# Routed experts: row transposes moved behind the up products, and silu ahead of the row copy

**Profile.** The page is one execution under the profiler, slowest core; times in us unless marked ns, Lnnn a source line. Parts: engine busy times, 40 slices in busy tenths (PEclk is TensorE's granted clock), DMA queues, the critical chain, the costliest instruction groups (busy, mean ns, idle before and its releaser), DMA issues.

```text
span 1889.9 us, 31894 instructions
## 1 busy us (share of the span) xinstructions
PE 1593.8 (84%) x11161; PEld 1019.0 (54%) x11162; DVE 1067.3 (56%) x1892; ACT 673.4 (36%) x1072; POOL 574.0 (30%) x534
## 2 busy tenths in 40 slices
PE   3425999999999999999999999988797788888840
PEld 1214666665666665676676676655454455555520
DVE  7867775874865865856767565443333333332336
ACT  3135434434434334434335333433232332222214
POOL 2222323322333332232232242032322232333327
PEclk9767999999999999999999999998888988998975
DMA  8002002013012021021011114234434444444456
GB/s 334 0 0 83 27 35 76 27 41 73 26 44 75 24 62 53 24 75 47 27 57 54 50 57 150 80 68 102 101 63 105 101 85 99 100 94 74 107 142 244
DMA packets 71295, 145.88 MB, mean 77 GB/s; under 512 B 17936, under 2 KB 17936, under 8 KB 69648
## 3 DMA queue, kind: packets, MB, share of 16 engines
q1 hardware_dynamic: 52416, 103.13, 16.7%
q0 software_dynamic: 18768, 41.24, 11.4%
HBM read 91.32 MB, written 53.02 MB: 76 GB/s over the span
## 4 chain that ended last, share of the span: by engine, by line
PE 60%; DVE 15%; issue 10%; DMA 10%; POOL 3%; ACT 2%; POOLq 0%; DVEq 0%; ACTq 0%; SPq 0%
PE bank L1020 15%; PE bank L1022 14%; PE bank L1021 14%; DMA work<-xn_rows,tok 8%; PE bank L1440 5%; PE bank L1442 4%; PE bank L1441 4%; DVE work L852 2%; DVE work L835 2%; PE bank L1029 2%; DVE work L1397 1%; DVE work L740 1%; PE bank L1449 1%; POOL ffn_rows L1283 1%; PE bank L1477 1%
## 5 line engine op out<-in xcount | busy, mean ns | idle before, releaser
L1020 PE MATMUL bank<-work,expert_w 128*128 128x256 f16 (+1 forms) x1792 | 533.6, 298 | 37.7 <-ACT expert_w L646 19.5
L1021 PE MATMUL bank<-work,expert_w 128*128 128x256 f16 (+1 forms) x1792 | 533.2, 298 | 0.0
L1022 PE MATMUL bank<-work,expert_w 128*128 128x256 f16 (+1 forms) x1792 | 533.0, 297 | 0.0
L1440 PE MATMUL bank<-expert_w,work 128*128 (+1 forms) x781 | 277.1, 355 | 15.7 <-issue 13.6
L1441 PE MATMUL bank<-expert_w,work 128*128 (+1 forms) x781 | 276.5, 354 | 0.0
L1442 PE MATMUL bank<-expert_w,work 128*128 (+1 forms) x781 | 276.4, 354 | 0.0
L1020 PEld LDWEIGHTS bank<-work,expert_w 128*128 128x128 f16 x1792 | 176.2, 98 | 117.5 <-issue 21.4
L1283 POOL DMA_INDIRECT ffn_rows<-work,tok x71 | 114.0, 1606 | 399.0 <-DVE work L1397 353.4
L1021 PEld LDWEIGHTS bank<-work,expert_w 128*128 128x128 f16 x1792 | 176.2, 98 | 77.3 <-issue 3.6
L1022 PEld LDWEIGHTS bank<-work,expert_w 128*128 128x128 f16 x1792 | 176.3, 98 | 64.0 <-issue 4.2
L1390 DVE COPY work<-bank 128x512 f16<-128x512 f16 x71 | 30.1, 425 | 239.0 <-PE bank L1477 239.0
(11 more groups left out here) (187 smaller groups left out, 2404.2 us busy)
## 6 DMA issues: line engine op xcount, KB each, us to landing
expert_w<-w_gate_up_in SPq DMA_DIRECT2D x32, 352.0 KB, 3.1
work<-w_gate_up_in SPq DMA_DIRECT2D x8, 1408.0 KB, 6.9
work<-x_in SPq DMA_DIRECT2D x8, 1024.0 KB, 7.3
x_rows<-work SPq DMA_DIRECT2D x8, 1024.0 KB, 4.3
xn_rows<-work SPq DMA_DIRECT2D x8, 1024.0 KB, 4.4
ffn_rows<-expert_w SPq DMA_DIRECT2D x32, 256.0 KB, 2.1
expert_w<-ffn_rows SPq DMA_DIRECT2D x8, 1024.0 KB, 6.8
expert_w<-w_down_main_in SPq DMA_DIRECT2D x16, 256.0 KB, 2.5
```

The source lines that it names most:

```text
L1020: nc.tensor.matmul(bank, left[0], right[0], start=first, stop=False)
L1021: nc.tensor.matmul(bank, left[0], right[1], start=False, stop=False)
L1022: return nc.tensor.matmul(bank, left[1], right[0], start=False, stop=last)
L1440: nc.tensor.matmul(bank, left[0], right[0], start=first, stop=False)
```

**Starting point.**

- Time, median of 3: 1881.01 us (1878.83 to 1884.64)
- Span of the profiled execution: 1889.9 us
- PE busy: 1593.8 us, 84%
- ACT busy: 673.4 us, 36%
- Chain that ended last: PE, DVE, DMA: 60%, 15%, 10%
- Chain: DMA work<-xn_rows,tok: 8%
- L1340, ScalarE's row copy: x71, mean 1023 ns
- L1449, row transposes on PE: 1218.0 to 1800.9 us

**Reference program.**

```python
for e in range(E):
    gu = x @ gate_up_proj[e].T
    gate, up = (gu[:, :I_MOE], gu[:, I_MOE:])
    cur = jax.nn.silu(gate) * up @ down_proj[e].T
    out = out + cur * combine[:, e:e + 1]
```

**Change tried.** On TensorE the transposes of the rows of tile j+1 move from the start of step j to between the up products of tile j and the down products of tile j-1. On ScalarE the silu of tile j comes ahead of the copy of the transposed rows of tile j+1. Nothing else changes; all instructions and waits stay as they are.

```diff
--- before.py
+++ after.py
@@ -1348,9 +1348,9 @@
                 nc.scalar.activation(hp[r][0], h[r], ACT.Copy).then_inc(s_ehh, 1)
 
             def step(j, u):
+                silu(j, u % 2)
                 if is_before(j, LAST):
                     x_out(j + 1, (u + 1) % 2)
-                silu(j, u % 2)
                 h_high(j, u % 2)
 
             def split(m, p):
@@ -1489,9 +1489,9 @@
 
 
             def step(j, u):
+                gate_up(j, u % 2, lambda: h_transpose(j - 1, (u + 1) % 2))
                 if is_before(j, LAST):
                     x_transpose(j + 1, (u + 1) % 2, (j + 1) // 2 if isinstance(j, int) else half_of(u + 1))
-                gate_up(j, u % 2, lambda: h_transpose(j - 1, (u + 1) % 2))
                 e_down(j - 1, (u + 1) % 2)
 
             def half_of(ahead):
```

**Outcome.** Faster: a run takes 6.3% less time than it did.

The changed kernel takes 1760.64 us, median of 3 (1759.39 to 1760.78), against 1881.01 us: ratio 0.9367, 95% interval 0.9332 to 0.9403, 120 us less. Runs of one kernel differ by up to 1.5% and ratios are taken over its fast runs alone, so a ratio can differ a little from that of the medians given beside it; the profiled executions span 1758.5 us after and 1889.9 us before, 131 us apart.

A forecast was written before the change was run, and what follows sets the result against it. It took TensorE's wait for gathers, in a two-tile loop of 16.7 us, as the bound; at most 149 us of gain less 25 us gave 124 us saved, 1757 us, range 1738 to 1796.

The forecast's parts named there:

- greatest possible gain: Expert stage: 71 tiles times 2.1 us, each step falling from 8.4 to 6.3 us, about 149 us at the most.
- the 2.3 us of slack: Expert stage: the changed two-tile loop of 10.3 us stays 2.3 us under two TensorE steps, 12.6 us.
- 2.6 us for each pair: TensorE's step behind the gather wait: 8.9 us against 6.3 us at full clock, mostly matmuls at the lower clock.
- The strongest way to lose: ScalarE: gathers as long as before, row copy with releases 0.6 us longer than down products per tile, 1924 us; slower 0.02.
- a cost: ScalarE: the 1.02 us row copy has only the down products' 1.9 us to hide behind; it should fit.

**Why the prediction was right.**

**The cause.** The kernel before was held in its expert stage by a loop that carries two tiles: output of tile j, its scatter, the gather of tile j+4 behind it in GpSimd's program order, the landing, and the row transposes at the head of TensorE's step. The prediction took this loop from the chain of waits. The proof is the run in which GpSimd alone was changed, the gather being issued ahead of the scatter: 1748.57 us, ratio 0.9313, with TensorE in the old order, 1.1 us of waits for gathers instead of 71.8, and a granted clock of 1.00 instead of 0.91 in the stage. The change reaches nearly the same by using the gather later instead of issuing it earlier: 10.5 us of such waits are left, the clock is 0.99, and the kernel takes 1760.64 us, ratio 0.9367.

**The sum.** The prediction set the old loop at 16.7 us for two tiles, the new one at 10.3 us, the two steps of TensorE at 12.6 us, and concluded that TensorE would pace the tiles at 6.3 us. The transposes of the changed kernel start 6.31 us apart, and the stage fell from 602 to 472 us. Of the greatest possible gain, 149 us, it took off 25 us for tiles already in rhythm, late gathers, the first tiles and the experts' loads; 120 us were measured, 1760.6 us against a forecast of 1757. One of these four reasons was worth nothing: from the sixth tile on, the row transposes of the kernel before start at least 6.95 us apart, so none was in rhythm. The size of the deduction was a guess, and that it came out within 4 us is partly luck.

**What is left.** 71 tiles at 6.31 us are 448 us, and the stage takes 472. TensorE still waits 10.5 us for gathers, in four waits, each at an expert's load. There a tile takes 9.1 us and the next 6.8 to 7.9 us, 15.7 of the 24 us. One of them in the timeline of the changed kernel (start us, us; L404 loads an expert's weights):

```profile
1278.07 0.35 SPq L404 DMA_DIRECT2D work<-w_gate_up_in  x1
...
1278.93 0.98 POOL L1276 DMA_INDIRECT work<-xn_rows,tok  x1 [0.30 <-issue]
...
1287.43 1.59 POOL L1283 DMA_INDIRECT ffn_rows<-work,tok  x1 [7.52 <-issue]
...
1287.90 0.62 PE L1449 MATMUL bank<-ident,work 128*128 128x128 f16 x8 [2.67 <-DMA work<-xn_rows,tok]
```

The gather of 1278.93 is issued 0.9 us behind the load of the next expert's weights, and the DMA engines are 75% busy from 1277 to 1288, against 43% from 1600 to 1610. Its rows are transposed 9.0 us after its issue, and the 2.3 us of slack don't cover that; TensorE waits 2.67 us. The rest lies at the first tiles and at the scatters of the last ones, 5.7 us apart with no products beside them.

**The clock.** The prediction counted 2.6 us for each pair as mostly matmuls at the lower clock behind a wait, and that proved a large part: of the 130 us by which the stage got shorter, 56 are busy time of TensorE for the same work (510 to 454 us) and 74 idle time. Some 0.5 us of each 2.6 was idle time and no clock, as told at the end. The windows of the kernel before, in and right behind a wait of 1.62 us that ended at 1347.18 (window, length, busy time of PE, PEld, DVE, ACT and POOL with the instructions, granted clock, DMA share, GB/s):

```profile
1346.00:1347.00 1.00, 0.00 (x0) 0.00 (x0) 1.00 (x2) 0.00 (x0) 0.00 (x0) 1.00 0.27 107
1347.00:1349.00 2.00, 1.31 (x13) 0.96 (x14) 0.07 (x1) 1.02 (x1) 1.59 (x1) 1.00 0.04 1
1349.00:1352.00 3.00, 3.00 (x17) 1.81 (x16) 0.09 (x1) 0.55 (x1) 0.98 (x1) 0.52 0.85 147
1352.00:1354.00 2.00, 2.00 (x13) 1.24 (x12) 0.53 (x2) 0.00 (x0) 0.00 (x0) 0.86 0.12 41
```

The clock was at its full level during the wait and fell to half, 1.2 GHz of 2.4, about 2 us after work resumed; the same products then started 0.29 us apart instead of 0.15. The Trainium skill, page "TensorE: Matmul & The Clock Gate", section "HAM oscillation — how this bites in real kernels", describes a matmul loop that falls back to the low clock at every DMA wait. The trace agrees for most of the waits: at 29 of the 34 the clock fell to half, during the wait or within 2 us behind it, for 109 us of the stage in all, and at five it did not; the stage ran at 0.91 with the waits and at 0.99 almost without them.

**The risk on ScalarE.** The strongest way to lose was that the row copy and its releases outlast the down products. They did not: the copy ends 0.7 us ahead of the next gate. ScalarE's half of the change gives nothing alone (ratio 0.997, interval 0.9924 to 1.0016). With TensorE's half alone the kernel took 1774.0 us, in a single run on another chip than the changed kernel's, 105 us less than the kernel before there instead of 120 us. In its trace the silu waits behind the copy and the output leaves 1.1 us later, half the slack. The prediction did not price this part; it names the copy as a cost only.

**How far the gain depends on the distance.** With the transposes between gate and up the loop is 12.1 us (7.9 us from a tile's output to the transposes four tiles on, then 0.45, 1.8 and 1.9 us for transposes, up and down products), just under the 12.6 us of two steps, and the kernel took 1777.3 us: 102 us of gain with 0.5 us of slack, where the change has 2.3. With a small GpSimd operation between scatter and gather, which issues the gather 1.0 us later, the changed kernel took 1773.8 us, ratio 0.9398 (0.9367 to 0.9429) to the kernel before without it: the slack takes the delay. The same operation in the kernel before cost 19 to 21 us. Only some 7 of these follow from the loop, as the later gather lands sooner, and the others stay open.

**What to carry to other kernels.**

Where an engine waits for a gather on one tile and not on the next, look for a loop through the issuing engine's program order: here a load stood behind a store that needed the result of an earlier tile. Add up the loop, divide by the tiles it carries and compare with the busy time of a step; if it is longer, either move the use later or issue the load ahead of the store, and once it is shorter, further slack helps only disturbed tiles. Count the time at the low clock behind the waits too: here TensorE's busy time fell by 56 us, beside 74 us of idle time.

**What the runs showed of the hardware.**

- In the kernel before, a gather was issued 1.9 us behind a scatter on the same queue and landed in 4.2 us (median). With a small GpSimd operation between the two it was issued 2.86 us behind the scatter and landed in 3.4 us (median of the 36 gathers whose landing is on record). So the gather landed 6.1 and 6.3 us behind the issue of the scatter, and 1.0 us of delay cost 0.2 us. The cause, a transfer held by the one ahead of it, is inferred from these two medians only. The Trainium skill, page "DMA: Bandwidth & Descriptors", section "Anatomy of one DMA — SWDGE (gpsimd) path", has a fit of 2.0 us plus bytes over 436e3; for the 262,144 bytes of a gather that is an estimate of 2.6 us, and the measured 3.4 and 4.2 us decide here.
- In the kernel before, four gathers were issued 0.9 us behind the load of an expert's weights. They landed in 8.8 to 9.2 us, against the median of 4.2 us.
- Behind a wait for a gather, TensorE of the kernel before stood idle for some 0.5 us between the transposes and the first product, which the profile calls issue: the gate products started 1.13 us after the transposes (1347.18 to 1348.31), against 0.45 us where there was no wait (1800.55 to 1801.00). Over the stage this was 13.6 us, and 1.1 us after the change. What TensorE does in that time stays open.
